# The last layer's output map, modulated product, scores and ranks joined into one loop over the batches

### Which function is being tuned?

```python
def _L2_ffn_ref(x, ..., wo, bo, uo, in_c):
    ...
    c_final, _ = lax.scan(step, c0, x)                  # over the 8 batches
    h = jnp.tanh(jnp.einsum('tbi,oi->tbo', x, wo) + c_final @ uo.T + bo)   # output map
    return h

def _L3_cond_ref(Efou, y, weight):                      # modulated product
    ys = y * scale
    d = jax.lax.rsqrt(jnp.einsum('bi,io->bo', ys * ys, weight * weight) + EPS)
    return jnp.einsum('bsi,io->bso', Efou * ys[:, None, :], weight) * d[:, None, :]

def _L3_ffn_ref(hidden_states, w_router, W1, b1, W2, b2):
    k = int(S * 0.5)
    scores = jnp.einsum('bsd,d->bs', hidden_states, w_router)
    top_scores, top_idx = jax.lax.top_k(scores, k)
    weights = jax.nn.sigmoid(top_scores)
    selected = jnp.take_along_axis(hidden_states, top_idx[:, :, None], axis=1)
    h = jax.nn.gelu(jnp.einsum('bkd,df->bkf', selected, W1) + b1)
    processed = jnp.einsum('bkf,fd->bkd', h, W2) + b2
    return jax.vmap(scatter_one)(hidden_states, top_idx, weights[:, :, None] * processed)

x = x + _L2_ffn_ref(_L2_cond_ref(...), ...)
x = x + _L3_ffn_ref(_L3_cond_ref(x, cond_1024, L3_cond_weight), ...)
```

### What does the change do?

The output map, the modulated product and the ranking run in one loop. Three output maps and two modulated products are made before it; in iteration j, PE makes the scores of j+1, turns `HT` of j, makes the output map of j+3, turns the base of j, makes the modulated product of j+2, and sums the ranks of j. ACT, DVE and POOL have matching orders. From the third batch on, the output map and the modulated product use the same two banks. The factors `d3` and what they need are made before the recurrence's first products. `hrow` moves to another buffer, and the device loops (`Fori`) of these stages are written out.

```diff
 # PE, ahead of the recurrence
+            pe.wait_ge(d3_in, 4)
+            for m in range(KD):
+                for k in range(KD):
+                    last = nc.tensor.matmul(banks[4][:, m * B:(m + 1) * B], w3sq[:, k, half_of(m)], ysq3[:, k], ...)
+            last.then_inc(d3_psum, 1)
             pe.wait_ge(wz_ready, 4)
             pe.wait_ge(uT_ready, 9)
+            pe.wait_ge(d3_ready, 1)
...
 # PE, behind it
-            with pe.Fori(0, B // 2) as j2: ...      # output map, demodulation, modulated product
+            def layer_out(j):
+                if 3 <= j:
+                    pe.wait_ge(c3_ready, j * 2 - 2)
+                for m in range(KD):
+                    nc.tensor.matmul(out_banks(j)[m][:], wz[:, 3, half_of(m)], ssm_y1[:, cols(j)], ...).then_inc(o2_psum, 1)
+            def condition(j):
+                pe.wait_ge(o2_sum, (j + 1 if j < 2 else min(j + 2, B)) * 2)
+                pe.wait_ge(xs3_ready, j * 2 + 2)
+                if j > 2:
+                    pe.wait_ge(c3_ready, j * 2)
+                ...                                  # 4 products into cond_banks(j), c3_psum
+            for j in range(AHEAD):                   # AHEAD = 3
+                layer_out(j)
+            for j in range(2):
+                condition(j)
             def scores(j):
+                pe.wait_ge(c3_ready, j * 2 + 2)
...
             for j in range(B):
                 if j + 1 < B:
                     scores(j + 1)
                 for h in range(2):
                     ...
                     turn_batch(j, HT, h, banks[h]).then_inc(row_psum, 1)
+                if j + AHEAD < B:
+                    layer_out(j + AHEAD)
                 pe.wait_ge(xh_sum, j + 1)
                 ...                                  # base of j
+                if j + 2 < B:
+                    condition(j + 2)
                 pe.wait_ge(beats_ready, j + 1)
                 ...                                  # ranks of j
 # ACT
             for j in range(B):
                 if j + 1 < B:
                     take_scores(j + 1)
+                if j + AHEAD < B:
+                    out_tanh(j + AHEAD)
                 ...                                  # sigmoid, rows (wait for the scatters of j-1), base
+                if j + 2 < B:
+                    cond_out(j + 2)
 # DVE, compare(j)
+                dve.wait_ge(c3_ready, j * 2 + 2)
                 V.tensor_tensor(x_t, x_t, HT[...], ALU.add).then_inc(xh_sum, 1)
+                if j + AHEAD < B:
+                    out_sum(j + AHEAD)
                 if j:
                     take_ranks(j - 1)
                 ...                                  # comparisons of j
                 ins.then_inc(beats_ready, 1)
+                if j + AHEAD < B:
+                    scale_in(j + AHEAD)              # waits for o2_added of j + AHEAD
 # DVE, ahead of the recurrence
+            dve.wait_ge(w3_loaded, 5 * 16)
+            link(V.tensor_scalar(ys3[:], condT[:], 1.0 / 16.0, None, ALU.mult))
+            ...                                      # ysq3, w3sq, wr3b; behind the turns of uT: d3
 # POOL
             for b in range(NBLK):
+                if b % NSUB == 0 and b // NSUB + AHEAD < B:
+                    add_out(b // NSUB + AHEAD)
                 pool.wait_ge(ranked, b // NSUB + 1)
                 ...                                  # scatter block b
```

More of the change, by code:

```diff
@@ L228, in build_program @@
         xrow3 = WA[:, 0:1024].rearrange("p (n s d) -> p n s d", n=2, s=ES)
-        hrow = WA[:, 5120:6144].rearrange("p (n d) -> p n d", n=GRING)
+        hrow = GB[:, 3072:4096].rearrange("p (n d) -> p n d", n=GRING)
         b3_row = WA[:, 3648:3904]
@@ L335, in build_program, with out_banks, cond_banks @@
         LAG = 2
+        AHEAD = 3
         def cols(j, n=TILE):
             return bass.ds(j * TILE, n)
+        def out_banks(j):
+            return (banks[0:2], banks[4:6], banks[2:4])[min(j, 2)]
+        def cond_banks(j):
+            return (banks[0:2], banks[4:6], banks[2:4])[min(j, 2)]
         def cols_of(b):
@@ L523, in _ @@
             picked = lambda x: x[0:NTOK].rearrange("(b n s p) d -> p b n s d", b=B, s=ES, p=P)
-            sp.wait_ge(o2_added, 2 * B + 4)
+            sp.wait_ge(o2_added, 2 * B)
             sp.dma_start(b3_row, t["L3_ffn_b2"].rearrange("(a d) -> a d", a=1).partition_broadcast(P)).then_inc(b3_loaded, 16)
@@ L645, in _, with add_out @@
             nc.gpsimd.memset(ssm_y1[NS:NS + 1], 1.0).then_inc(prefer_ready, 1)
[L646 to L654, removed]
+            def add_out(j):
+                for m in range(KD):
+                    pool.wait_ge(o2_tanh, j * 2 + m + 1)
+                    x_t = XT[:, m, cols(j)]
+                    nc.gpsimd.tensor_tensor(x_t, x_t, y2[:, j % 2, m], ALU.add).then_inc(o2_added, 1)
+            for j in range(AHEAD):
+                add_out(j)
             for b in range(NBLK):
+                if b % NSUB == 0 and b // NSUB + AHEAD < B:
+                    add_out(b // NSUB + AHEAD)
                 pool.wait_ge(ranked, b // NSUB + 1)
@@ L893, in _ @@
                 nc.scalar.copy(wz[:, g], banks[g][0:NS + 1, 0:D]).then_inc(wz_ready, 1)
+            act.wait_ge(d3_ready, 1)
+            nc.scalar.activation(d3[:], d3[:], ACT.Sqrt).then_inc(d3_ready, 1)
             for h in range(2):
@@ L918, in _, with out_tanh, cond_out @@
                 nc.scalar.activation(cpart[:, m], banks[6 + m][:], ACT.Identity, bias=gb2[:, 3, m:m + 1]).then_inc(cpart_ready, 1)
[L919 to L931, removed]
+            def out_tanh(j):
+                for m in range(KD):
+                    act.wait_ge(o2_sum, j * 2 + m + 1)
+                    nc.scalar.activation(y2[:, j % 2, m], y2[:, j % 2, m], ACT.Tanh).then_inc(o2_tanh, 1)
+            def cond_out(j):
+                for m in range(KD):
+                    act.wait_ge(c3_psum, j * 2 + m + 1)
+                    nc.scalar.activation(HT[:, m, cols(j)], cond_banks(j)[m][:], ACT.Identity, scale=d3[:, m, j:j + 1]).then_inc(c3_ready, 1)
             def take_scores(j):
@@ L937, in take_scores @@
                 nc.scalar.copy(srow[:, j % 2], banks[6][:]).then_inc(s3_row, 1)
+            for j in range(AHEAD):
+                out_tanh(j)
+            for j in range(2):
+                cond_out(j)
             take_scores(0)
@@ L1436, in _ @@
                 mixture_tile(j)
+            dve.wait_ge(w3_loaded, 5 * 16)
+            link(V.tensor_scalar(ys3[:], condT[:], 1.0 / 16.0, None, ALU.mult))
+            V.tensor_tensor(ysq3[:], ys3[:], ys3[:], ALU.mult).then_inc(d3_in, 1)
+            V.tensor_tensor(w3sq, w3c, w3c, ALU.mult).then_inc(d3_in, 1)
+            for k in range(KD):
+                V.tensor_scalar(wr3b[:, k], ones[:], wr3[:, k:k + 1], None, ALU.mult).then_inc(d3_in, 1)
             dve.wait_ge(uT_psum, 1)
@@ L1444, in _ @@
                                 ALU.mult).then_inc(uT_ready, 1)
+            dve.wait_ge(d3_psum, 1)
+            link(V.tensor_scalar(d3[:].rearrange("p k b -> p (k b)"), banks[4][:, 0:KD * B], 1e-8, None, ALU.add))
+            V.reciprocal(d3[:], d3[:]).then_inc(d3_ready, 1)
             dve.wait_ge(softplus_log, 1)
@@ L1490, in _, with out_sum, scale_in @@
             dve.wait_ge(cpart_ready, 2)
[L1491 to L1516, removed]
+            def out_sum(j):
+                for m in range(KD):
+                    dve.wait_ge(o2_psum, j * 2 + m + 1)
+                    if j >= 2:
+                        dve.wait_ge(o2_added, (j - 2) * 2 + m + 1)
+                    V.tensor_tensor(y2[:, j % 2, m], out_banks(j)[m][:], cpart[:, m], ALU.add).then_inc(o2_sum, 1)
+            def scale_in(j):
+                dve.wait_ge(o2_added, j * 2 + 2)
+                if j >= 2:
+                    dve.wait_ge(c3_psum, (j - 2) * 2 + 2)
+                for k in range(KD):
+                    V.tensor_scalar(hid[:, j % 2 * 2 + k], XT[:, k, cols(j)], ys3[:, k, j:j + 1], None, ALU.mult).then_inc(xs3_ready, 1)
+            for j in range(AHEAD):
+                out_sum(j)
+                if j:
+                    scale_in(j - 1)
+            scale_in(AHEAD - 1)
             link(V.memset(first_row, -float(TILE)))
@@ L2019, in _ @@
                 last.then_inc(wz_psum, 1)
+            pe.wait_ge(d3_in, 4)
+            for m in range(KD):
+                for k in range(KD):
+                    last = nc.tensor.matmul(banks[4][:, m * B:(m + 1) * B], w3sq[:, k, half_of(m)], ysq3[:, k],
+                                            start=k == 0, stop=k == KD - 1)
+            last.then_inc(d3_psum, 1)
             pe.wait_ge(wz_ready, 4)
             pe.wait_ge(uT_ready, 9)
+            pe.wait_ge(d3_ready, 1)
             for j in range(B):
@@ L2064, in _ @@
                 last.then_inc(cpart_psum, 1)
[L2065 to L2090, removed]
@@ L2091, in _ @@
-            pe.wait_ge(c3_ready, 2 * B + 2)
+            def layer_out(j):
+                if 3 <= j:
```

(10 more changed lines are left out.)

### What does the profiler show before the change?

One profiled execution on the slowest core, in us unless ns is written; L12 is line 12 of the kernel. 1 busy time (PEld: TensorE's weight loads), 2 busy tenths in 40 slices (PEclk: granted clock), 3 DMA queues, 4 the chain that ended last, 5 costly groups with the idle time before them and its releaser, 6 DMA issues.

```text
span 3055.0 us, 72385 instructions
## 1 busy us (share of the span) xinstructions
PE 2748.5 (90%) x27918; PEld 2110.3 (69%) x27918; DVE 1474.0 (48%) x7505; ACT 853.2 (28%) x2708; POOL 435.8 (14%) x544
## 2 busy tenths in 40 slices
PE   7997888888888888869999999799997999998788
PEld 5776777777777777758888888455882333486477
DVE  5665666666666666641111111466442666643632
ACT  1222222222222222222222222111452332433332
POOL 1001000000000000001111111233440000002232
PEclk6555555555555555559999999899997999999989
DMA  9992000000000000026656665421444321000123
GB/s 307 383 356 79 10 10 10 10 7 10 10 10 10 10 10 10 8 80 199 201 182 203 196 183 180 157 86 44 130 136 159 115 103 57 0 0 2 37 84 101
DMA packets 218377, 296.45 MB, mean 97 GB/s; under 512 B 57800, under 2 KB 160816, under 8 KB 216816
## 3 DMA queue, kind: packets, MB, share of 16 engines
q1 hardware_dynamic: 200752, 243.81, 24.4%
q0 software_dynamic: 17344, 48.78, 4.4%
HBM read 167.60 MB, written 124.94 MB: 96 GB/s over the span
## 4 chain that ended last, share of the span: by engine, by line
PE 79%; DVE 8%; issue 5%; ACT 5%; DMA 1%; POOL 1%; another core or an unknown queue 0%; SPq 0%; POOLq 0%; DVEq 0%; ACTq 0%
PE bank L1636 20%; PE bank L1772 9%; PE bank L1784 9%; PE bank L1623 8%; ACT gate_r L706 3%; DVE rhpart L1107 3%; PE bank L1856 3%; PE bank L1954 3%; PE bank L1998 3%; PE bank L2056 3%; PE bank L1907 2%; PE bank L1918 2%; PE bank L2154 2%; PE bank L2166 2%; PE bank L1865 1%
## 5 line engine op out<-in xcount | busy, mean ns | idle before, releaser
L1636 PE MATMUL bank<-h_high,WB 128*128 128x8 f16 x9216 | 420.1, 169 | 71.0 <-DVE h_high L1123 38.4
L1636 PEld LDWEIGHTS bank<-h_high,WB 128*128 128x128 f16 x9216 | 338.2, 105 | 173.8 <-DVE h_high L1123 80.4
L1636 PE MATMUL bank<-rhpart,WB 128*128 128x8 f16 x6144 | 287.9, 171 | 87.5 <-DVE rhpart L1107 84.1
L1636 PEld LDWEIGHTS bank<-rhpart,WB 128*128 128x128 f16 x6144 | 242.0, 106 | 133.4 <-DVE rhpart L1107 127.4
L1772 PE MATMUL bank<-WA,WB 128*128 128x256 f32 x1248 | 310.2, 382 | 6.9 <-DMA WA<-in_L_ffn_b 6.9
L1784 PE MATMUL bank<-WB,hid 128*128 128x256 f32 x1248 | 313.9, 379 | 0.0
L1636 PE MATMUL bank<-h_low,WB 128*128 128x8 f16 x4608 | 299.5, 171 | 0.3
L1623 PE MATMUL bank<-XT,WB 128*128 128x128 f32 x768 | 295.4, 481 | 0.0
L1772 PEld LDWEIGHTS bank<-WA,WB 128*128 128x128 f32 x1248 | 239.2, 192 | 39.7 <-issue 7.3
L748 ACT ACTIVATE hid<-bank,b_up 128x256 f32<-128x256 f32 x312 | 148.0, 474 | 395.5 <-PE bank L1772 394.3
L1784 PEld LDWEIGHTS bank<-WB,hid 128*128 128x128 f32 x1248 | 234.7, 191 | 29.9
(11 more groups left out here) (356 smaller groups left out, 4205.4 us busy)
## 6 DMA issues: line engine op xcount, KB each, us to landing
WB<-in_L_ffn_w SPq DMA_DIRECT2D x78, 1024.0 KB, 8.0
tile_rows<-WA SPq DMA_DIRECT2D x32, 2176.0 KB, 21.0
WA<-tile_rows SPq DMA_DIRECT2D x78, 272.0 KB
GB<-gates SPq DMA_DIRECT2D x8, 2048.0 KB
WA<-expert_rows SPq DMA_DIRECT2D x16, 512.0 KB
WB<-expert_rows SPq DMA_DIRECT2D x16, 512.0 KB
WA<-in_L_ffn_b SPq DMA_DIRECT2D x40, 128.0 KB, 8.2
GB<-in_x SPq DMA_DIRECT2D x8, 512.0 KB, 7.7
```

What stands on the lines that cost most here:

```text
L1636: last = nc.tensor.matmul(bank[:, m * width + s * B:m * width + (s + 1) * B], wpart[:, g, w, k, m * P:(m + 1) * P], part[a][:, k * B:(k + ...
```

### How long did it take before?

| what | value |
|---|---|
| time, median of 3 runs | 3055.76 us (3054.84 to 3056.25) |
| the profiled execution: its own time, its span | 3056.77 us, 3055.0 us |
| PE, DVE, ACT, POOL busy, share of the span | 90%, 48%, 28%, 14% |
| stretch 2600 to 2650: PE, DVE, ACT busy of 50 us | 47.38, 37.20, 19.84 |
| stretch 2860 to 2880: PE, DVE, ACT, POOL busy of 20 us; granted clock | 12.94, 17.95, 7.71, 5.32; 1.00 |
| stretch 2880 to 2900: the same | 14.96, 19.03, 6.46, 13.96; 0.84 |
| stretch 2900 to 2920: the same | 11.13, 16.41, 7.72, 13.52; 0.76 |

### What was expected?

The merged orders' closed loop through scatters, ACT's eviction, PE and DVE was taken to bound the stretch, giving back what the seams free. 3055.8 + 1 (stretch) + 6 (factors ahead of the recurrence) = 3063 us, range 3048 to 3075.

### What happened to the run time?

About level: a run takes 0.43% more time than it did.

| | before | after |
|---|---|---|
| median of 8 runs, us | 3055.86 (3053.81 to 3057.17) | 3068.63 (3067.18 to 3070.3) |
| ratio to before, 95% interval | | 1.0043 (1.0032 to 1.0054) |
| profiled execution: its time, its span, us | 3056.77, 3055.0 | 3072.27, 3070.5 |
| PE, DVE, ACT, POOL busy, share of the span | 90%, 48%, 28%, 14% | 90%, 48%, 28%, 14% |

The account below looks back on a forecast made before the run.

Parts of the forecast that it names:

- The closed loop: Merged loop, slots through scatters, ACT's eviction, PE and DVE back to slots: 16.7 to 17 us per batch for three batches.
- PE's work behind the wait: In the merged loop after ACT's eviction: scores about 2.0 us, turn of HT 1.1, output map 1.8.
- The fifth and sixth periods: Last two periods counted in the merged loop: about 16.6 us together.
- The time to the first slots: Start of the merged stretch: first slots near 2834.5 us, with the first output map at 2800.9 us before.
- The balance of the merged stretch: First output map to first turn of picked rows: the pipeline gives back all that the seams free, +1 us.
- The demodulation factors: Their chain, moved ahead of the recurrence where PE waits for DVE: adds 5 to 9 us, taken as +6.
- the scaling of 4.2 us: DVE scaling in the demodulation chain: may or may not repeat ahead of the recurrence, hence the 5 to 9 us range.
- the 9.0 us chain of the factors: Demodulation chain from 2819.07 to 2828.04 us: leaves the merged stretch, freeing 9.0 us there.
- The other side: Merged loop closes only once or twice, PE's 11.5 us per batch bounds: about 3042 us; chance of faster 0.17.

### Why was the prediction right in direction and short in size?

The main cause is the order of ScalarE's program. In the merged loop, ScalarE evicts the modulated product of batch j+2 behind the row copies of batch j, which wait until the scatters of batch j-1 have landed. PE makes the scores of j+2, turns the next batch and makes an output map only behind that eviction, and VectorE adds that map before it makes the slots (the row numbers that the scatters need) that release the next scatters. The loop closes on itself: the slots came 17.7, 19.0 and 18.1 us apart, where before they came every 7.1 to 7.3. With the eviction alone put ahead of the row copies, these three became 13.7 us each, and the kernel took 3049.2 us, 0.24% less than the one before, instead of 0.43% more.

**The closed loop.** The forecast traced this loop step by step and gave it 16.7 to 17 us per batch, three times, then 12.8 us. Measured: 18.3 us on average, then 12.5. The mechanism held; the size was short by about 4 us over three periods. The term that was mis-sized is PE's work behind the wait, taken from rows where PE had been at work: scores about 2.0 us, turn 1.1, output map 1.8, 4.9 together. In the kernel after, these three steps took 6.3, 7.7 and 6.7 us; the scores alone took 3.66 to 3.78, after PE had stood idle for 5.7 us. The other steps of the loop took 1.3 us less than counted, over three periods. With eight extra products in each of five such gaps, the granted clock between 2842 and 2914 us rose from 0.79 to 0.95, that is, more of it at 2.4 and less at 1.2 GHz, and two of the three periods fell to 16.7 and 16.0 us, about what the forecast had said; the first stayed at 17.7, with its scores at 3.68. That kernel took 3066.4 us against 3057.7 of before beside it, a saving that its times alone don't tell from none. The Trainium skill, "TensorE: Matmul & The Clock Gate", section "What's actually happening", says that activity releases the throttle; the trace agrees at three of the five filled waits.

**The fifth and sixth periods**, the last two that the forecast counted. Forecast 16.6 us together, measured 20.5 (7.7 and 12.8). The trace shows the same eviction, waited for once more (5.8 us, then the scores of the last batch at 3.78), and a scatter that took 4.14 us to land where the trace of before had 2.40. With the eviction early, the two took 14.3 us.

**The time to the first slots.** Forecast 33.6 us after the first output map, measured 36.5. The forecast gave no terms for this figure; the rows of after show three places that took longer. The modulated products of the first two batches took 8.80 us, where one batch later in the trace took 3.70, and the granted clock was 0.81 in them. VectorE's first two scalings took 2.87 us instead of 0.97 while GpSimd was adding. And the comparisons of the first batch, which began beside GpSimd's additions, took 5.2 us instead of 3.2, so that PE stood waiting for them for 1.4 us.

**The balance of the merged stretch**, from the first output map to the first turn of picked rows. The forecast said +1 us, measured +11.4 (133.0 against 121.6): 2.9 from the start, about 4 from the three long periods, 4 from the fifth and sixth. That was its largest error.

**The demodulation factors.** Forecast +6 us ahead of the recurrence, from a range of 5 to 9 whose upper end had the scaling of 4.2 us repeat; measured +2.1 in after, below that range. The scaling took 0.19 us, and the rest of the chain ran in large part beside other work: PE began the products that follow it 12.9 us behind the mixture's last one, where before it was 11.2. This error ran against the others and hid 4 us of them, by luck: the sum of 3063 us lies 6 below the measured 3068.6. The forecast also had the 9.0 us chain of the factors leave the stretch. With only the factors moved, the merged stretch became 2.4 us shorter, not 9, and the whole kernel took 3055.5 against 3056.5 us, no difference: GpSimd's additions, which end at about the same time in both kernels, had covered the first half of that chain.

**The other side.** 3042 us were named for the case that the loop didn't close. With the eviction early and VectorE's scaling moved behind the slots, the merged kernel took 3044.1 us. That the two figures agree is in part luck: the forecast had the merged stretch lose 20 us and the part ahead gain 6, and in this kernel the stretch lost 14.1. But the overlap was there to be had, and the place of the eviction in ScalarE's program, not the amount of work, decided the sign.

**What was not the cause.** VectorE waited 4.6 us per period for GpSimd's additions. Moving that scaling alone took the wait away and left the three long periods at 17.8, 19.1 and 18.1 us; the kernel took 3064.1 us. Once the eviction was early, the same move was worth 5 to 6 us.

What stays open is why the scores stayed slow behind two of the filled waits, the first (3.68 us) and the fourth (3.20).

### What carries over to other kernels?

When stages are merged into one loop, write down for each engine what its next instruction waits for, and follow one item round until the engine's own order leads back to the start: the length of that ring is the period, whatever the busy shares say. An instruction that feeds another engine's critical work should not stand behind a wait for a transfer that it doesn't need. And a chain of small steps in a seam is worth only what sticks out behind the other engine that is still finishing the stage.

### What did the runs show of the hardware?

The same scaling of 128x16 numbers took 4.20 us in before and 0.19 us in after, where GpSimd was idle. In before GpSimd was adding 128x512 blocks all the while and finished at about 2823.24 us, just before this instruction's end at 2823.27. A scaling of 64x2 numbers earlier in before ended with a GpSimd instruction too, at about 2629.27; in after, with GpSimd idle, it took 0.10 us (start us, us, engine, line, operation, in before):

```profile
2803.59 19.65 POOL L653 TENSOR_TENSOR XT<-XT,GB 128x512 f32 x16 [174.34 <-ACT GB L923]
...
2819.07 4.20 DVE L1501 TENSOR_SCALAR ys<-condT 128x16 f32<-128x16 f32 x1
```

```profile
2625.75 3.50 POOL L645 MEMSET WA<- 1x4096 f32 x1 [326.25 <-PE bank L2012]
...
2626.33 2.95 DVE L1446 TENSOR_SCALAR small<-small 64x2 f32<-64x2 f32 x1
```

A pair of 128x512 scalings took 2.87 us beside GpSimd's additions and 0.88 elsewhere, while VectorE's additions that read a bank kept their 0.69 us beside GpSimd in before. A long "busy" row of a tiny instruction can thus be a wait, and in these rows it was one. The Trainium skill, "SBUF — State Buffer", section "SBUF: two separate sides", says that VectorE and GpSimd share a pair of ports as an exclusive lock; the trace agrees, but it shows the small instruction held over about three of GpSimd's back-to-back additions (1.27 us each), not over one. Two comparisons in after that began with such additions took 1.32 and 1.44 us instead of 0.28 and 0.41, about one addition each.
